# First four row tiles turned by TensorE, and seven products summed in PSUM for 16 tile pairs

**Profile.** One profiled execution on the slowest core, in us unless ns is written; L12 is line 12 of the kernel. 1 busy time (PEld: TensorE's weight loads), 2 busy tenths in 40 slices (PEclk: granted clock), 3 DMA queues, 4 the chain that ended last, 5 costly groups with the idle time before them and its releaser, 6 DMA issues.

```text
span 3149.0 us, 54906 instructions; the slowest of 8 cores (3069.6 to 3149.0 us)
## 1 busy us (share of the span) xinstructions
PE 3004.5 (95%) x20618; PEld 2055.4 (65%) x20660; DVE 1717.0 (55%) x2471; ACT 1349.6 (43%) x2119; POOL 323.6 (10%) x518
## 2 busy tenths in 40 slices
PE   3888999999989999999999999999999999999997
PEld 2787888888878854868668677684444444444443
DVE  2364555666667648523667777642544554454454
ACT  3445654444444456676657666652111111111111
POOL 0011111111111111111111111110000000000000
PEclk9999998899999999999999999999999999999999
DMA  8879997788878779365465656618332333333331
GB/s 252 284 218 249 285 257 224 199 224 232 243 205 240 206 255 281 116 195 142 150 170 158 194 147 184 168 45 327 122 125 96 108 130 111 104 122 116 108 116 67
DMA packets 303814, 564.66 MB, mean 179 GB/s; under 512 B 150080, under 2 KB 196288, under 8 KB 289472
## 3 DMA queue, kind: packets, MB, share of 16 engines
q1 hardware_dynamic: 267680, 401.74, 44.8%
q0 software_dynamic: 35872, 159.40, 14.9%
HBM read 372.85 MB, written 154.66 MB: 168 GB/s over the span
## 4 chain that ended last, share of the span: by engine, by line
PE 78%; DMA 8%; DVE 5%; issue 3%; SPq 3%; ACT 2%; POOL 1%; DVEq 0%; ACTq 0%; POOLq 0%
PE psA L893 16%; PE psA L945 15%; PE psB L945 15%; PE psA L929 9%; PE psB L929 9%; PE psA L917 8%; DMA xnT<-xn 4%; PE psB L917 4%; PE psB L903 2%; DMA slab<-wfc 1%; SPq L747 1%; DVE st L998 1%; DVE xr L1013 1%; DMA slab<-W 1%; SPq L802 1%
## 5 line engine op out<-in xcount | busy, mean ns | idle before, releaser
L893 PE MATMUL psA<-xnT,wt 128*128 128x256 bf16 x8192 | 955.6, 280 | 87.8 <-DMA xnT<-xn 57.8
L893 PEld LDWEIGHTS psA<-xnT,wt 128*128 128x128 bf16 x8192 | 821.2, 100 | 205.1 <-issue 92.5
L990 DVE TENSOR_TENSOR_SCAN hTr<-gt,hTr 128x256 f32<-128x256 f32 x248 | 183.1, 742 | 382.8 <-ACT hTr L1240 381.8
L945 PE MATMUL psB<-w,hs 128*128 128x512 fp8e4 x1600 | 349.9, 379 | 0.0
L945 PE MATMUL psA<-w,hs 128*128 128x512 fp8e4 x1600 | 349.9, 379 | 0.0
L917 PE MATMUL psA<-xn1T,wq 128*128 128x512 bf16 x1330 | 293.8, 379 | 2.6 <-ACT zb L1292 1.0
L945 PEld LDWEIGHTS psA<-w,hs 128*128 128x128 bf16 x1600 | 156.6, 98 | 188.7
L945 PEld LDWEIGHTS psB<-w,hs 128*128 128x128 bf16 x1600 | 156.5, 98 | 188.8
L1231 ACT ACTIVATE gt<-psA,bT_sb 128x256 f32<-128x256 f32 x256 | 120.2, 470 | 314.0 <-PE psA L893 303.1
L917 PEld LDWEIGHTS psA<-xn1T,wq 128*128 128x128 fp8e4 x1360 | 132.9, 98 | 159.8 <-issue 1.5
L1258 ACT ACTIVATE slab<-slab 128x1024 f32<-128x1024 f32 x160 | 168.0, 1050 | 120.0 <-DMA slab<-wfc 83.7
(11 more groups left out here) (101 smaller groups left out, 3877.5 us busy)
## 6 DMA issues: line engine op xcount, KB each, us to landing
slab<-wfc SPq DMA_DIRECT2D x160, 512.0 KB, 6.5
slab<-wpj SPq DMA_DIRECT2D x160, 512.0 KB, 4.8
pc<-h_s SPq DMA_DIRECT2D x64, 640.0 KB, 5.5
h_s<-hst_b POOLq DMA_DIRECT2D x140, 256.0 KB, 3.4
xr<-x POOLq DMA_DIRECT2D x32, 1024.0 KB, 9.0
x_s<-xr POOLq DMA_DIRECT2D x32, 1024.0 KB, 9.2
xb<-x_s SPq DMA_DIRECT2D x64, 512.0 KB, 4.2
xin<-x SPq DMA_DIRECT2D x31, 1024.0 KB, 7.7
```

Of the source, the lines that this page charges most:

```text
L893: mm = e.matmul(bank[:, role * CHA:(role + 1) * CHA], wt[:, j, role, ct * P:(ct + 1) * P], xnT[k % 2][:, ct, :], start=(ct == 0), stop=(ct ...
L945: mm = e.matmul(bank, rows[:, ht, :], w7[m, c][:, ht, :], start=(ht == 0), stop=(ht == HH - 1))
L990: e.tensor_tensor_scan(out=hidden(k, j, 0, CHA), data0=gt[(nth - 1) % 2][:, :], data1=hidden(k, j, 0, CHA), initial=init, op0=ALU.mult, op ...
```

**Starting point.**

| | before |
|---|---|
| median of 3 executions (lowest to highest) | 3142.96 us (3128.62 to 3254.67) |
| profiled execution: its own time, span of the slowest core | 3150.55 us, 3149.0 us |
| spans of the 8 cores | 3069.6 to 3149.0 us |
| TensorE matmul busy | 3004.5 us (95%) |
| VectorE, ScalarE, GpSimd busy | 1717.0 (55%), 1349.6 (43%), 323.6 us (10%) |
| matmuls of stage 1 (L893) | 955.6 us, 8192 of them |
| DMA traffic | 564.66 MB, mean 179 GB/s |

**Reference program.**

```python
# x: (16, 2048, 2048); W: (4096, 2048); w_fc: (5120, 2048); w_proj: (2048, 5120)
params = einsum('btc,dc->btd', layernorm(x), W) + b
gates, values = split(params, 2)
h = scan(h_t = sigmoid(gates)_t * h_(t-1) + tanh(values)_t)     # along the sequence
x = x + layernorm(h)
h = einsum('bsd,hd->bsh', layernorm(x), ternary(w_fc))
h = square(relu(h))
x = x + layernorm(einsum('bsh,dh->bsd', h, ternary(w_proj)))
# ternary(w): +-mean|w| where |w| > 0.7 mean|w|, otherwise 0
```

**Modification.** The first four row tiles get buffers of their own and are loaded at the start, the third and fourth behind the first four pieces of W. They are turned by TensorE (16 transposes of 128x128 in bf16 each, through PSUM), and one half of a tile is copied to xnT by VectorE and the other by ScalarE. Ten pairs of chunk 1 instead of nine are made during chunk 0, from its pair 4 on. In stage 2 the seven products follow another form of the scheme (Winograd's), in which products are summed in three PSUM banks (chains A, B, C): ScalarE copies a partial sum out and the next product continues in the same bank. Two groups are interleaved, product by product, and 16 pairs instead of 14 are made so. The two plain tiles ahead of them move behind them.

```diff
-NS = 14
+NS = 16
-AHEAD = 9
+AHEAD = 10
+EARLY = 4
...
 SEVEN = (
-    (5, ((1, 2), (1, 1)), (), ()),
-    (2, ((2, 1), (2, 2)), (), ()),
-    (3, (), (((1, 2), "add"), ((2, 2), "rsub")), ((1, 2),)),
-    (1, (), (((1, 1), "rsub"), ((2, 2), "add")), ()),
-    (7, (), (((1, 1), "add"),), ()),
-    (4, (), (((1, 1), "add"), ((2, 1), "add")), ((1, 1), (2, 1))),
-    (6, (), (((2, 2), "sub"),), ((2, 2),)),
+    (1, "A", (1, 1), None, None),
+    (2, "C", None, (1, 1), (1, 1)),
+    (6, "A", (1, 2), None, None),
+    (5, "B", (2, 2), None, None),
+    (7, "A", None, (2, 2), (2, 2)),
+    (3, "B", None, (1, 2), (1, 2)),
+    (4, "A", None, None, (2, 1)),
 )
...
+    for m, chain, put, add, end in SEVEN:
+        for g in groups:
...
+                do("seven", q, g, m)
...
-    for i in range(NW):
+    for i in range(NW - 1):
         do("w_in", i)
+    do("row_in", 2)
+    do("row_in", 3)
+    do("w_in", NW - 1)
...
+    early(0)
+    early(1)
+    do("turn_pe", 0)
+    do("turn_pe", 1)
     for j in range(NP):
-        step(WL, 2 if j else 1)
+        step(WL, 2)
+        if j == 5:
+            step(ROWS)
...
         gemm1(0, j)
+        if j in (0, 1):
+            early(2 + j)
         do("scan", 0, j)
-        if j >= NP - AHEAD:
-            gemm1(1, j - (NP - AHEAD))
-            do("scan", 1, j - (NP - AHEAD))
+        if j in (1, 2):
+            do("turn_pe", 1 + j)
+        if 4 <= j < 4 + AHEAD:
+            gemm1(1, j - 4)
+            do("scan", 1, j - 4)
...
-        for ht in plain[:FIRST]:
-            fc(q, ht)
-        for g in range(0, NS, 2):
-            for n, _ in enumerate(seven(q, g)):
+        for g in range(0, NS, 4):
+            for m in seven(q, g, g + 2):
...
+                        p.wait_ge(s_id16, 1)
+                        p.wait_ge(s_norm1, w("norm1", n))
...
+                        for h in range(2):
+                            for b in range(8):
+                                c = slice((8 * h + b) * P, (8 * h + b + 1) * P)
+                                mm = e.transpose(psT[n % 2 * 2 + h][:, b, :], row_of(n)[1][:, c], id16[:, :])
+                            mm.then_inc(s_turn, 1)
...
+                        elif m == 6:
+                            p.wait_ge(s_put, w("put", q, g, (1, 1)))
+                        elif m == 7:
+                            p.wait_ge(s_put, w("put", q, g, (1, 2)))
+                        elif m == 3:
+                            p.wait_ge(s_put, w("put", q, g, (2, 2)))
+                        else:
+                            p.wait_ge(s_add, w("add", q, g, (2, 2)))
...
-                                              operand(q, m)[:, ct, :], start=(ct == 0), stop=(ct == K2 - 1))
+                                              operand(q, m)[:, ct, :], start=(m in (1, 2, 5) and s == 0 and ct == 0),
+                                              stop=(ct == K2 - 1), skip_group_check=True)
```

More of the change, by code:

```diff
@@ L127, in rows @@
     def rows():
-        do("row_in", TA)
+        do("row_in", EARLY)
         yield
-        for n in range(TA, T // P):
+        for n in range(EARLY, T // P):
             do("stats1", n)
@@ L270, in fc, with seven @@
             do("h_store", "fc", q, ht - 1)
[L272 to L290, removed]
+    def seven(q, *groups):
+        for m, chain, put, add, end in SEVEN:
+            for g in groups:
+                if m in (1, 2, 5):
+                    take_bank("seven", q, g, chain)
+                if put:
+                    take_z("seven", q, g, put)
+                    mark("put", q, g, put)
+                if add:
+                    mark("add", q, g, add)
+                if m in (2, 7):
+                    take_hst("seven", q, g, end[0])
+                if end:
+                    if not add:
+                        take_z("seven", q, g, end)
+                    mark("fin", "seven", q, g, end)
+                do("seven", q, g, m)
+                if m in (3, 4):
+                    do("h_store", "seven", q, g, end[0])
+                yield m
     def chunk_stored(q):
@@ L481, in plan @@
                 do("wx_place", g)
-        for ht in plain[:FIRST]:
-            fc(q, ht)
-        for g in range(0, NS, 2):
-            for n, _ in enumerate(seven(q, g)):
-                if not end and n < 6:
-                    prep_two(0.34 if phase[0] == "abs" else 0.28)
+        for g in range(0, NS, 4):
+            for m in seven(q, g, g + 2):
+                if not end and m != 4:
+                    prep_two(0.3 if phase[0] == "abs" else 0.25)
         if end:
-            slot_free += [(i, [("seven", q, NS - 2, 6)]) for i in range(3)]
+            slot_free += [(i, [("seven", q, NS - 2, 4)]) for i in range(3)]
             a_in(0, 1, 1)
@@ L495, in plan @@
                 do("w7_in", m)
-        for n, ht in enumerate(plain[FIRST:]):
+        for n, ht in enumerate(plain):
             if not end:
@@ L584, in build_program @@
         hst_b = [sb(cf, f"hst_b{i}", [P, TF, HG, P], BF16) for i in range(NST)]
-        wx2 = sb(cf, "wx2", [P, 1, 3, 1024], QDT)
+        wx2 = sb(cf, "wx2", [P, 2, 3, 1024], QDT)
         cf.close()
         sb(est, "below", [P, 39 * 1024], FP8)
+        pt = contextlib.ExitStack()
+        for i in range(4):
+            pt.enter_context(nc.psum_tensor(f"psgap{i}", [P, 512], F32))
+        psT = [pt.enter_context(nc.psum_tensor(f"psT{i}", [P, 8, P], BF16)) for i in range(4)]
+        pt.close()
         psA = [est.enter_context(nc.psum_tensor(f"psA{i}", [P, 512], F32)) for i in range(4)]
@@ L599, in build_program @@
         rs = contextlib.ExitStack()
-        sb(rs, "gap5", [P, 146 * 1024], FP8)
-        xs = sb(rs, "xs", [P, C], F32)
+        sb(rs, "gap5", [P, 88 * 1024], FP8)
+        xne = [sb(rs, f"xne{i}", [P, C], BF16) for i in range(3)]
+        sb(rs, "gap6", [P, 4 * 1024], FP8)
+        xs = [sb(rs, f"xs{i}", [P, C], F32) for i in range(3)]
         rs.close()
@@ L609, in build_program @@
         q5 = [sb(rf, f"q5_{i}", [P, 5, 512], QDT) for i in range(2)]
-        tx = sb(rf, "tx", [P, KC // 2, CHF // 2], BF16)
-        wx0 = sb(rf, "wx0", [P, 9, 3, 1024], QDT)
+        wx0 = sb(rf, "wx0", [P, 10, 3, 1024], QDT)
         rf.close()
         xn1T = [xn1T0, xn1T1]
-        wx = [t[:, g] for t, n in ((wx0, 9), (wx1, 4), (wx2, 1)) for g in range(n)]
+        wx = [t[:, g] for t, n in ((wx0, 10), (wx1, 4), (wx2, 2)) for g in range(n)]
         rh = contextlib.ExitStack()
@@ L658, in build_program @@
         w = plan()
-        LAST_SEVEN = ("seven", NF - 1, NS - 2, 6)
+        LAST_SEVEN = ("seven", NF - 1, NS - 2, 4)
         DONE_W = 2 * NP
@@ L667, in xin_nth, with row_of @@
         def xin_nth(n):
-            return n if n else 1
+            return n - 2 if n else 1
         def turn_nth(n):
-            return sum((m // 2 - n // 2) % 2 == 0 for m in range(n + 1) if m != 1)
+            return sum((m // 2 - n // 2) % 2 == 0 for m in range(EARLY, n + 1))
+        def row_of(n):
+            return (xs[n - 1], xne[n - 1]) if 0 < n < EARLY else (xin, xn)
         def xr_nth(k, tt):
@@ L687, in operand @@
             quarter = lambda t, r, c: t[:, (r - 1) * K2:r * K2, (c - 1) * T2:c * T2]
[L688 to L693, removed]
+            return {1: quarter(x, 1, 1), 2: quarter(x, 2, 1), 3: quarter(x, 2, 2), 5: quarter(o, 1, 1),
+                    6: quarter(o, 1, 2), 7: quarter(o, 2, 1), 4: quarter(o, 2, 2)}[m]
+        XSUM_NTH = {5: 1, 6: 2, 7: 3, 4: 4}
         def wq_of(g, r, c):
@@ L800, in _ @@
                         else:
-                            p.wait_ge(s_seven, w("seven", q - 1, NS - 2, 6))
+                            p.wait_ge(s_seven, w("seven", q - 1, NS - 2, 4))
                         e.dma_start(out=xn1T[q % 2][:, :, tt * P:(tt + 1) * P], in_=xh_d[n],
@@ L866, in bank_empty @@
                     elif what == "seven":
[L867 to L870, removed]
+                        q, g, chain = at
+                        if chain == "A":
+                            p.wait_ge(s_fin, 2 * w("fin", "seven", q, g, (2, 1)) - 1)
                         else:
-                            p.wait_ge(s_put, w("put", q, g, puts[-1]))
+                            p.wait_ge(s_add, w("add", q, g, {"B": (1, 2), "C": (1, 1)}[chain]))
                     elif what == "prod":
@@ L896, in _ @@
                         mm.then_inc(s_gemm1, 1)
+                    elif what == "turn_pe":
+                        n, = at
+                        p.wait_ge(s_id16, 1)
+                        p.wait_ge(s_norm1, w("norm1", n))
+                        if n >= 2:
+                            p.wait_ge(s_even, n - 1)
+                            p.wait_ge(s_odd, n - 1)
+                        for h in range(2):
[3 more added lines that the diff above has]
+                            mm.then_inc(s_turn, 1)
                     elif what == "trans":
@@ L899, in _ @@
                         p.wait_ge(s_scan, w("scan", k, j))
```

(103 more changed lines are left out.)

91 lines of the change are left out of this document (46 added, 45 removed).

**Forecast.** The prediction took TensorE, busy for 95% of the span, as the bound, with W's arrival bounding the start. 20 to 25 us at the start and 12.5 us in stage 2 made about 35 us less: 3105 us, range 3082 to 3130.

**Effect.** The kernel now needs 2.2% more time.

The changed kernel takes 3201.22 us (median of 4 executions), the kernel before 3135.79 us (4 executions beside it). In some executions of any of these kernels the cores of one die run at a lower granted clock and take longer; both medians above contain one such execution (3587.63 and 3254.67 us), while the ratios, and all times further on, leave them out. The ratio is 1.0224, with a 95% interval of 1.016 to 1.0289: slower by about 2%. The forecast was 3105 us, faster by 1%.

The account below looks back on a forecast made before the run.

Parts of the forecast that it names:

- W should come at about 316 GB/s, and 26 pairs be done near 135 us: Start: 37.7 MB of W and rows need about 120 us, some 5 us stall; 26 pairs instead of 25, gaining 20 to 25 us.
- The first product near 30 us, hardly earlier: Start of stage 1: first tiles must still be loaded, normalised and copied, so the first product comes near 30 us.
- TensorE bounds what follows, so the gain stays: After the start: the 20 to 25 us gained there last, since TensorE is the limit from then on.
- Three products lie between, so I expect no stall: Stage 2 chains in PSUM: a continuing product waits for a copy, but three products of 1.75 us lie between; no stall.
- The saving of the products: Stage 2: 64 x 0.219 = 14.0 us become 112 x 0.109 = 12.2 us, saving 1.8 us, over seven chunks 12.5 us.
- The slower case that was named: Stage 2: copies 1 us late in four of seven rounds of all 28 passes lose 112 us, giving about 3220 us.

**Why the prediction was wrong.**

**The main cause.** The change took away two pieces of slack in the order of the work, and each costs more than the change saves. One is the lead of the casts of W: with it put back alone, stage 1 (the first product) ends 46 us earlier (1069.2 against 1114.9 us, means over the cores of two and three profiled runs) and the kernel goes from 1.0224 to 1.0101 of the time before. The other is the time in stage 2 between the work on the second weight (its absolute values and signs, on ScalarE and VectorE) and the next chunk's first products: with the last four plain tiles of a chunk freed of this work alone, stage 2 falls from 1080.5 to 1037.6 us and the kernel to 1.0096. With both put back it stands at 0.996. The kernel before, with nothing altered but that its chunks end in eight plain tiles that all carry this work behind the next chunk's row loads, has nearly the whole loss of stage 2 too: 1078.8 instead of 1040.2 us. With these row loads out of the way, issued 39 us before the next chunk, eight such tiles cost it nothing (1036.4 us). So the slack was needed where the stall that the row loads make and the work on the second weight fall together.

**"W should come at about 316 GB/s, and 26 pairs be done near 135 us": the step that failed.** The forecast took the transfer rate of the kernel before as a limit that would hold, and overlooked that the change removes the calls that cast W a pair ahead. In the changed kernel the casts of a pair stand in VectorE's and ScalarE's order behind the recurrence of the pair before, which waits for TensorE. TensorE waited for them 16 times, 51.8 us in all, and W came at 186 GB/s between 80 and 120 us because its buffers were not freed (core 0). The 26 pairs were done at 194 us (mean over the cores). With the casts put back a pair ahead, W came at 311 GB/s and the pairs were done at 140 us, so the rate and the rest of this estimate were about right.

**"The first product near 30 us, hardly earlier": too cautious.** It ran at 23.2 us (31.6 before, core 0): turned by TensorE, the first row tiles were ready 8 us sooner than through the DMA transposes.

**"TensorE bounds what follows, so the gain stays": about half of it.** With the casts put back a pair ahead, 26 pairs are done at 140 us, where the kernel before is as far at 162 us (means over the cores): some 20 us ahead, as forecast. At the end of stage 1 it is 9 us (1069.2 against 1078.0), a small difference between two runs and three where kernels with the same stage 1 differ by up to 28 us. TensorE's waits for DMA transposes of later row tiles and for the sums that add the recurrence's result to the rows grow meanwhile from 38.6 to 49.9 us (means over the cores of three runs with the old start, without its first wait for a tile, and of two with the casts ahead). After its first product TensorE is idle in stage 1 as long as before (66.2 against 65.4 us), so that little more than the earlier first product is left. That these waits grow because the row tiles start with less lead was not tested.

**"Three products lie between, so I expect no stall": the second step that failed.** The forecast counted the distance of a chain's products and left out what else stands in the order of the engine that copies. ScalarE and VectorE also prepare the second weight, piece by piece as it arrives, and the four DMA transposes that load the next chunk's rows hold the queue in front of these pieces, in one case for 15.1 us. In the kernel before two plain tiles without weight work at a chunk's end and two at the next one's head (14 us) let them catch up. In the changed kernel none is left: the tiles at the head moved behind the sevens, four of the twelve plain tiles became seven-product ones, and all eight that remain carry the work. TensorE's idle time in stage 2 rose from 12.0 to 57.0 us on core 0 (8.0 to 50.0 on average), 46.5 us of it in six waits for VectorE's sums of the next chunk's rows and ScalarE's copies out of PSUM, all in the first 25 us of a chunk.

The Trainium skill ("PSUM — Partial Sum Buffer", section "Engine vs sequencer instructions") states that the queues of ScalarE and VectorE are strictly first in, first out. The trace agrees: in one chunk of the changed kernel VectorE's sums of the rows began at 1682.43 us, behind steps on the weight, though TensorE had been in that chunk since about 1664.3 us and had read the same rows.

**The saving of the products was right in kind.** Two pairs more by seven products were put at 12.5 us over seven chunks. (The forecast speaks of two tiles; its 64 matmuls are those of four, and the sum is right.) With four plain tiles freed of weight work TensorE's busy time in stage 2 is 9 us less than before (1023.5 against 1032.2 us, means over the cores). Stage 2 as a whole gains 2.6 us, since TensorE is idle for 14.1 us in it instead of 8.0; on core 0 10.1 us of that are waits for copies, of which the kernel before had 0.6 us. Whether the chains cost this in any case, or a rest of the backlog does, was not tested.

**A slower clock is part of the loss.** The same matmuls of stage 2 took 1030.5 us of busy time in the changed kernel and 1023.5 us with four plain tiles freed (means over the cores), on core 7 1032.2 and 1022.7 us. The windows of stage 2 on core 7 (columns: window, its length, busy us of PE, PEld, DVE, ACT and POOL with instructions, granted clock, DMA share, GB/s), the changed kernel:

```profile
1127.90:2209.20 1081.30, 1032.20 (x7830) 771.55 (x7829) 455.75 (x497) 672.32 (x1050) 124.86 (x170) 0.97 0.57 165
```

and with the last four plain tiles of a chunk freed:

```profile
1137.20:2177.10 1039.90, 1022.73 (x7832) 767.20 (x7830) 456.08 (x497) 668.42 (x1050) 124.85 (x170) 1.00 0.62 170
```

A mean granted clock of 0.97 says that for a part of the stretch it was at the lower of its levels, 1.2 instead of 2.4 GHz. In the changed kernel this went with the standstills: after a wait of 13.71 us on core 0 the next 32 matmuls took 4.97 us at a granted clock of 0.73, and the 32 behind them 3.66 us at 1.00. It makes 7 of the 43 us of stage 2, 9.5 us on core 7. In stage 1 it makes 15 of the 46 us: the same matmuls took 994.3 us with the changed start and 979.3 us with the casts put back ahead (means over the cores of three and of two runs).

**The slower case that was named** (copies 1 us late in four of seven rounds throughout, 3220 us) came near the time by luck and not by its mechanism: on core 0 there were four waits of 6.5 to 13.7 us and two of about 2 us, all within the first 25 us of a chunk, and no steady loss in the chains. About half of the loss (37 of 77 us) came from stage 1, of which this case does not speak.

**What to carry to other kernels.**

When a diff reorders work, list for each in-order engine what stands ahead of the instruction that TensorE will wait for, and what that in turn waits for; a distance counted in products says nothing of it. A call that runs one step ahead, or a tile without side work, is a buffer: look in the trace for what it absorbs before it is moved (here a stall of up to 15 us at a chunk's end, and a cast behind each recurrence). If a transfer rate falls after a change, look first at who frees the buffers.

**What the runs showed of the hardware.**

Four DMA transposes of 128 rows of 2048 bf16 values held the issuing queue for 9.82 to 15.62 us in the chunks of stage 2 of the kernel before and for 12.06 to 15.10 us in the changed one (core 0), and plain loads behind them on the queue come that much later: ScalarE's longest wait for a piece of weight to take signs of was 14.8 us behind four in a row and 6.8 us with loads in between (core 1 of the changed kernel and of the one with its row loads spread). The queue ran ahead of the engines where its own waits allowed: with the row loads written at the fifth of twelve plain tiles of a chunk, they were issued 39 us before the next chunk, at the time of the first of these tiles.

TensorE's granted clock in stage 2 was 1.00 in the kernel before and 0.97 in the changed one, where waits of 6.5 to 13.7 us stood in an otherwise busy stretch; the same matmuls took 7 us more in it than in the kernel with four plain tiles of a chunk freed of weight work, whose longest wait there was 4.7 us on core 0.
